# Two-layer warp kernel: one pass of maximum per two groups of keys, loads begun in the sweep before, four banks of sums, map stores waited for one by one

## The diff under test

- Store of the far map: its own semaphore count and its own wait, issued after the halo loads; more blank steps before each wait for a map store (ScalarE 3 to 8 or 7), VectorE's blanks moved by 1, 2 and 4; `far` is cleared later.
- Far rounds: the matmuls of groups g and g+1 add into the same bank before one maximum; the pass that drops losing keys compares each key with both groups (256 columns in place of 128).
- The loads of the first two tiles (and, from sweep 2 on, of the first two half tiles of table rows and gates) of the next sweep are issued at the end of the sweep before; a mixing sweep waits for GpSimd's last index work before it loads table rows. Tile buffers are numbered with a shift for this.
- Sums of sweeps 4 and 5 go round four banks (4, 5, 2, 3) in place of two; the far rounds of unit 3 wait for the rows that are under way.
- The pace of the index steps in sweep 1 is 0.5 per row in place of 0.42.

```diff
-                dve.wait_ge(s_codest, (u + 1) * 16 * 4)
-                yield from piece(V.memset(far, 0.0))
-                yield from blanks(5 * cuts)
+                yield from blanks(5 * cuts + 1)
                 dve.wait_ge(s_halo, (u + 1) * 16 * 6)
...
+                dve.wait_ge(s_farst, u * 16 * 4 + 16 * 2)
+                yield from piece(V.memset(far, 0.0))
...
-                        link(V.tensor_scalar(eqm[g % 2], ps[:, bank, at:at + PX], tgt[:, g:g + 1], None, ALU.is_equal))
-                        link(V.scalar_tensor_tensor(eqm[g % 2], ps[:, bank, at + PX:at + 2 * PX], src[:, g:g + 1], eqm[g % 2],
+                        link(V.tensor_scalar(eqm[g % 2], ps[:, bank, 0:2 * PX], tgt[:, g:g + 1], None, ALU.is_equal))
+                        link(V.scalar_tensor_tensor(eqm[g % 2], ps[:, bank, 2 * PX:4 * PX], src[:, g:g + 1], eqm[g % 2],
                                                     ALU.is_gt, ALU.mult, accum_out=lose[:, g:g + 1]))
...
-                        for h in range(TBLK // 2):
+                        for h in range(TBLK // 2) if g % 2 else ():
...
                             V.tensor_tensor(far[:, g // 8, two], far[:, g // 8, two], ps[0:TROWS, two, 0:W], ALU.max).then_inc(s_max, 1)
...
-                yield from blanks(2)
+                yield from blanks(4)
                 dve.wait_ge(s_farld, (u + 1) * 16 * 2)
...
-                    yield from blanks(2 * BLANKS)
+                    yield from blanks(2 * BLANKS + 4)
...
-                    act.dma_start(farmap[i].rearrange("(b e) -> b e", b=BLK), each(s1m)[i]).then_inc(s_codest, 16)
-                yield from blanks(3)
-                act.wait_ge(s_codest, (u + 1) * 16 * 4)
+                yield from blanks(8)
+                act.wait_ge(s_codest, (u + 1) * 16 * 2)
...
                 yield
+                for i in range(2):
+                    act.dma_start(farmap[i].rearrange("(b e) -> b e", b=BLK), each(s1m)[i]).then_inc(s_farst, 16)
+                yield from blanks(8)
+                act.wait_ge(s_farst, u * 16 * 4 + 16 * 2)
...
-                            nc.tensor.matmul(acc, h[0][:, b * TROWS:(b + 1) * TROWS], h[2], start=True, stop=False)
-                            nc.tensor.matmul(acc, h[1][:, b * TROWS:(b + 1) * TROWS], h[3], start=False, stop=True).then_inc(s_put, 1)
+                            nc.tensor.matmul(acc, h[0][:, b * TROWS:(b + 1) * TROWS], h[2], start=g % 2 == 0, stop=False)
+                            nc.tensor.matmul(acc, h[1][:, b * TROWS:(b + 1) * TROWS], h[3], start=False, stop=g % 2 == 1).then_inc(s_put, 1)
...
+            SB = 4 if listed else 2
+            def slot(t):
+                return (t + shift) % FR
+            def sums(r):
+                return (4, 5, 2, 3)[r % SB]
...
+                        next_tile(0)
+                        if mixing:
+                            sp.wait_ge(s_sxp, (u_mix + 1) * H)
+                            sp.wait_ge(s_path, u_idx)
                             alone(sp, "sp")
+                            ahead = strips_of(mixed)
+                            for j in range(2):
+                                load_rows(mixed, j, 3 if mixed >= 2 else 2, ahead)
+                        next_tile(1)
...
-                        if m >= 2:
-                            pe.wait_ge(s_y, R - 1)
+                        if m >= SB:
+                            pe.wait_ge(s_y, R - SB + 1)
...
-                            nc.tensor.matmul(ps[:, 4 + r % 2, 0:W], minus[:, :], tile(t)[:, r * W:(r + 1) * W], start=True, stop=False)
+                            nc.tensor.matmul(ps[:, sums(r), 0:W], minus[:, :], tile(t)[:, r * W:(r + 1) * W], start=True, stop=False)
...
-        sweep(0, None, 0, None)
-        sweep(1, None, 1, 0, pace=0.42, spell=99)
-        sweep(2, 0, 2, 1, spell=11)
-        sweep(3, 1, 3, 2, pace=1.15, spell=3)
-        sweep(4, 2, None, 3, pace=1.15)
-        sweep(5, 3, None, None)
+        sweep(0, None, 0, None, follows=(None, 1, 4, 2))
+        sweep(1, None, 1, 0, pace=0.5, spell=99, shift=2, follows=(0, 2, 4, 0), begun=(2, 0))
+        sweep(2, 0, 2, 1, spell=11, follows=(1, 3, 4, 2), begun=(2, 0))
+        sweep(3, 1, 3, 2, pace=1.15, spell=3, shift=2, follows=(2, None, 3, 0), begun=(2, 2))
+        sweep(4, 2, None, 3, pace=1.15, follows=(3, None, 3, 2), begun=(2, 2))
+        sweep(5, 3, None, None, shift=2, begun=(2, 2))
```

More of the change, by code:

```diff
@@ L287, in build @@
         iota = part(W, 128, F16)
-        eqm = [part(PX) for _ in range(2)]
+        eqm = [part(2 * PX) for _ in range(2)]
         small = part(16 * 13).rearrange("p (a b) -> p a b", b=16)
@@ L381, in build @@
         s_gatest = sem("s_gatest")
+        s_path = sem("s_path")
         s_found = sem("s_found")
@@ L384, in build @@
         steps = {"v": 0}
-        tabled = [0]
+        tabled, rowed = [0], [0]
         s_less, less = sem("s_less"), [0]
@@ L610, in vector @@
                             dve.wait_ge(s_bcast, o * 8 + g // 2 + 1)
-                        bank, at = g // 2 % 2, g % 2 * 2 * PX
-                        link(V.tensor_scalar(eqm[g % 2], ps[:, bank, at:at + PX], tgt[:, g:g + 1], None, ALU.is_equal))
-                        link(V.scalar_tensor_tensor(eqm[g % 2], ps[:, bank, at + PX:at + 2 * PX], src[:, g:g + 1], eqm[g % 2],
+                        bank = g // 2 % 2
+                        link(V.tensor_scalar(eqm[g % 2], ps[:, bank, 0:2 * PX], tgt[:, g:g + 1], None, ALU.is_equal))
+                        link(V.scalar_tensor_tensor(eqm[g % 2], ps[:, bank, 2 * PX:4 * PX], src[:, g:g + 1], eqm[g % 2],
                                                     ALU.is_gt, ALU.mult, accum_out=lose[:, g:g + 1]))
@@ L634, in vector @@
                             one_hot(g + 1)
-                        for h in range(TBLK // 2):
-                            i, two = g * (TBLK // 2) + h, slice(2 * h, 2 * h + 2)
-                            dve.wait_ge(s_put, o * (16 * TBLK) + 2 * i + 2)
+                        for h in range(TBLK // 2) if g % 2 else ():
+                            i, two = g // 2 * (TBLK // 2) + h, slice(2 * h, 2 * h + 2)
+                            dve.wait_ge(s_put, o * (16 * TBLK) + g * TBLK + 2 * h + 2)
                             if i >= 2:
-                                dve.wait_ge(s_max, o * (8 * TBLK) + i - 1)
+                                dve.wait_ge(s_max, o * (4 * TBLK) + i - 1)
                             V.tensor_tensor(far[:, g // 8, two], far[:, g // 8, two], ps[0:TROWS, two, 0:W], ALU.max).then_inc(s_max, 1)
-                    dve.wait_ge(s_max, o * (8 * TBLK) + 8 * TBLK)
+                    dve.wait_ge(s_max, o * (4 * TBLK) + 4 * TBLK)
                 step(V.memset(cnt, 0.0), "fartable")
@@ L790, in scalar @@
                 yield from after(act, clock, "halo")
-                for i in range(2):
-                    act.dma_start(farmap[i].rearrange("(b e) -> b e", b=BLK), each(s1m)[i]).then_inc(s_codest, 16)
-                yield from blanks(3)
-                act.wait_ge(s_codest, (u + 1) * 16 * 4)
+                yield from blanks(8)
+                act.wait_ge(s_codest, (u + 1) * 16 * 2)
                 for i in range(2):
@@ L813, in scalar @@
                     act.dma_start(cols32, const["c_cols"]).then_inc(s_cols, 16)
-                yield from blanks(3)
-                act.wait_ge(s_farst, (u + 1) * 16 * 2)
+                yield from blanks(7)
+                act.wait_ge(s_farst, (u + 1) * 16 * 4)
                 for i in range(2):
@@ L839, in tensor @@
                 nc.tensor.transpose(ps[0:1, 0, 0:128], small[:, 12, 2:3], ident[:, :]).then_inc(s_pe, 1)
-                yield from after(pe, clock, "octs0")
+                if u < 3:
+                    yield from after(pe, clock, "octs0")
+                else:
+                    while clock[0] < born["octs0"]:
+                        yield
+                    pe.wait_ge(s_v, mark["octs0"])
+                    pe.wait_ge(s_y, rowed[0])
                 if tabled[0]:
@@ L851, in tensor @@
                         for e in range(2):
-                            g, at = 2 * h + e, e * 2 * PX
+                            g, at = 2 * h + e, e * PX
                             nc.tensor.matmul(ps[:, h % 2, at:at + PX], tgt[:, g:g + 1].to_broadcast([128, PX]), ident[:, :],
                                              start=True, stop=True)
-                            last = nc.tensor.matmul(ps[:, h % 2, at + PX:at + 2 * PX], src[:, g:g + 1].to_broadcast([128, PX]),
+                            last = nc.tensor.matmul(ps[:, h % 2, at + 2 * PX:at + 3 * PX], src[:, g:g + 1].to_broadcast([128, PX]),
                                                     ident[:, :], start=True, stop=True)
@@ L861, in tensor @@
                         for b in range(TBLK):
-                            i = g * TBLK + b
-                            if i >= 4 and b % 2 == 0:
-                                pe.wait_ge(s_max, o * (8 * TBLK) + i // 2 - 1)
```

(90 more changed lines are left out.)

## What the kernel has to compute

```python
center = jnp.einsum('nchw,oc->nohw', feature, w_center)
step = jax.nn.relu(jnp.einsum('nchw,oc->nohw', feature, w_step))
prob = jax.nn.sigmoid(jnp.einsum('nchw,oc->nohw', feature, w_prob))
offset = jnp.transpose(center * step, (0, 2, 3, 1)) * STRIDE
...
th = jnp.minimum(jnp.round(gh[None] + offset[..., 0]), h - 1)
tw = jnp.minimum(jnp.round(gw[None] + offset[..., 1]), w - 1)
tgt = jnp.mod((th * w + tw).reshape(n, h * w).astype(jnp.int32), h * w)
sample = jax.vmap(lambda idx: grid_flat.at[idx].set(grid_flat))(tgt).reshape(n, h, w, 2)
...                                   # every pixel writes its place to its target, the last one wins
sampled = _grid_sample_bilinear(feature, ngrid)
proped = sampled * prob + feature * (1.0 - prob)
return feature * prob + proped * (1.0 - prob)
```

## Baseline

| | |
|---|---|
| Time, median of 3 | 8455.55 us |
| Profiled execution: its own time | 8434.24 us |
| Profiled execution: span | 8432.4 us |
| Mean granted TensorE clock | 0.841 |
| TensorE (PE) busy | 6406.4 us, 76% |
| VectorE (DVE) busy | 5428.3 us, 64% |
| ScalarE (ACT) busy | 3576.5 us, 42% |
| GpSimd (POOL) busy | 4059.8 us, 48% |
| DMA, mean | 198 GB/s |

### Profiler output for the unedited kernel

The page is one execution under the profiler, slowest core; times in us unless marked ns, Lnnn a source line. Parts: engine busy times, 40 slices in busy tenths (PEclk is TensorE's granted clock), DMA queues, the critical chain, the costliest instruction groups (busy, mean ns, idle before and its releaser), DMA issues. The chain is left out here.

```text
span 8432.4 us, 94535 instructions
## 1 busy us (share of the span) xinstructions
PE 6406.4 (76%) x26004; PEld 2855.8 (34%) x26004; DVE 5428.3 (64%) x12569; ACT 3576.5 (42%) x7030; POOL 4059.8 (48%) x8264
## 2 busy tenths in 40 slices
PE   7875656477766997879958776789767737888887
PEld 3332322133322343334533333344433313333333
DVE  5327476275863532956688852967899824777776
ACT  5654424233222443323303334756416626554554
POOL 5547554454344243733405435744415345666664
PEclk9997888688987998889989888899987767676777
DMA  6885647566457787665605677665415545666665
GB/s 253 307 295 185 220 151 223 163 222 217 164 188 202 247 284 240 215 199 179 208 31 198 232 233 238 205 179 173 131 54 179 179 107 183 212 212 208 219 219 180
DMA packets 517215, 1673.06 MB, mean 198 GB/s; under 512 B 122776, under 2 KB 142739, under 8 KB 474988
## 3 DMA queue, kind: packets, MB, share of 16 engines
q1 hardware_dynamic: 214084, 827.28, 31.2%
q10 hardware_dynamic: 238152, 763.42, 24.1%
q0 software_dynamic: 64480, 76.57, 5.2%
HBM read 949.35 MB, written 727.71 MB: 199 GB/s over the span
## 5 line engine op out<-in xcount | busy, mean ns | idle before, releaser
L1084 DVE TENSOR_TENSOR ps<-ps,arena 128x400 f32<-128x400 f32 x1600 | 929.0, 581 | 1943.3 <-PE ps L1227 895.0
L1026 POOL TENSOR_TENSOR arena<-arena 128x32 f32<-128x32 f32 (+8 forms) x3082 | 948.5, 347 | 2253.3 <-PE ps L1249 2252.8
L1353 ACT ACTIVATE arena<-ps 128x400 f32<-128x400 f32 x1600 | 799.2, 500 | 2899.8 <-PE ps L1212 1018.3
L1219 PE MATMUL ps<-arena,minus 128*128 128x400 f32 x2800 | 1527.4, 631 | 272.1 <-DVE arena L1086 229.7
L1249 PE MATMUL ps<-arena,w_conv 128*10 128x400 f32 x3200 | 1366.8, 534 | 148.3 <-ACT arena L1311 72.7
L1192 POOL DMA_INDIRECT arena<-table,gidx x800 | 864.1, 1080 | 874.2 <-PE ps L1236 596.5
L1311 ACT ACTIVATE arena<-ps 10x400 f32<-10x400 f32 x1600 | 783.5, 491 | 1053.7 <-PE ps L1249 905.9
L1262 PE MATMUL ps<-ident,arena 128*128 128x128 f32 x5000 | 809.3, 302 | 478.0 <-ACT arena L1327 250.6
L1236 PE MATMUL ps<-arena 128*64 128x400 f32 x3200 | 910.1, 653 | 314.1 <-ACT arena L1367 197.7
L1227 PEld LDWEIGHTS ps<-ident,arena 100*128 100x128 f32 x6400 | 750.8, 159 | 980.0 <-issue 887.5
L1327 ACT ACTIVATE arena<-ps 128x512 f32<-128x512 f32 (+1 forms) x1400 | 729.2, 550 | 809.0 <-PE ps L1262 451.3
(11 more groups left out here) (211 smaller groups left out, 6613.1 us busy)
## 6 DMA issues: line engine op xcount, KB each, us to landing
arena<-x SPq DMA_DIRECT2D x200, 1600.0 KB
arena<-table SPq DMA_DIRECT2D x400, 800.0 KB
table<-arena ACTq DMA_DIRECT2D x400, 512.0 KB
y<-arena ACTq DMA_DIRECT2D x200, 800.0 KB
arena<-y SPq DMA_DIRECT2D x100, 1600.0 KB
out<-arena ACTq DMA_DIRECT2D x200, 800.0 KB
table<-arena ACTq DMA_DIRECT2D x200, 576.0 KB
conv<-arena ACTq DMA_DIRECT2D x800, 31.2 KB
```

The source lines that it names most:

```text
L1026: last = E.tensor_tensor(tmp[:, :, at:at + size], cols[:, :, y + to:end + to:step], cols[:, :, y:end:step], ALU.subtract)
L1084: V.tensor_tensor(d, d, g, ALU.mult).then_inc(s_mix, 1)
L1219: nc.tensor.matmul(ps[:, 4 + r % 2, 0:W], minus[:, :], tile(t)[:, r * W:(r + 1) * W], start=True, stop=False)
L1353: nc.scalar.activation(gate[r % 2], ps[:, 6 + r % GB, 0:W], ACT.Copy).then_inc(s_gcopy, 1)
```

## Measured

Faster: a run takes 1.7% less time than it did.

The changed kernel takes 8318.4 us (median of 8 runs, 8314.44 to 8342.79), against 8459.75 us before (8 runs beside them, 8442.65 to 8500.68): 141 us less, a ratio of 0.9833, 95% interval [0.9814, 0.9851]. The forecast of 8180 us had the side right and nearly twice the gain; the measured time lies in its range of 8060 to 8340, 22 us from the upper end. The profiled execution has a span of 8313.1 us.

The account below looks back on a forecast made before the run. Bound by TensorE's stream of rows with waits between it, VectorE and transfers, and by VectorE in far rounds. Terms 80 + 65 + 70 + 60 = 275 us off 8455 gave 8180 us, range 8060 to 8340.

Parts of the forecast that it names:

- The far rounds: In eight far rounds, halved maxima take 127 us off VectorE, wider comparisons add 33 us; 80 us taken as gain.
- Four banks: In sweeps 4 and 5, TensorE's first matmul of a row waits less for VectorE's earlier add: 70 us gain.
- First loads: At five sweep boundaries, opening table transfers of about 15.4 us leave the chain of waits: 65 us gain.
- Map stores: In VectorE's mix, spreading store waits over more rows returns a tenth of 634 us of waits: 60 us gain.
- The way to the other side: Added blanks and later clearing push index steps past the last row, TensorE idle: about 240 us, giving 8520 us.

## Afterwards

### Why the forecast had the side and half the size

**What made the kernel faster.** The far rounds, the stretches in which only TensorE and VectorE work and no row is under way. With their part of the change alone in the kernel before, the time fell from 8461 to 8398 us (ratio 0.9917), nearly half of the 141 us of the whole change, by shortening each of eight rounds from 73.6 to about 66.4 us. The rest came in three pieces that are small and less sure: the first loads about 30 us (8348 us without them), the map stores about 20 (8334 us without them, not told from none), the faster pace of the index steps in sweep 1 about 17 (8444 us with it alone). The four banks gave nothing that can be told from none (8325 us without them, 8318 with). By the ratios the five pieces are 70 + 36 + 23 + 18 + 1 = 148 us. That is near 141, but each piece is uncertain by 15 us or more, so the agreement is no proof that nothing is missing.

**The far rounds, 80 us forecast, 64 to 70 measured.** The mechanism was right: VectorE bound the round, no row ran beside it, halving the maxima shortened it. The forecast took 127 us off and put 33 on. In one round the maxima fell from 30.3 to 15.1 us of VectorE's time, and each of the 32 comparisons grew by 0.13 us, as forecast. Two things were over-sized. Number times mean length counts the overlap of neighbouring maxima twice: half of them is 127 us by that product and 121 by the busy time (242.5 us for all). And VectorE's busy time fell by 9.5 us a round, of which 2.0 us came back as idle time; most of that is one new wait of 1.9 us for TensorE's matmuls before VectorE writes a factor again. The 1.04 ns a column of the comparison fits the Trainium skill's page "VectorE: DVE Perf Modes", section "Why PSUM operands drop a tier", which has float32 operations with a PSUM operand run at the plain rate; the trace agrees, 352 to 485 ns for 128 columns more.

**Four banks, 70 us forecast, nothing measured.** This is the step that failed. The forecast priced it from TensorE's 229.7 us of waits for VectorE's add, and said in the same breath that "the one-hot factors and ScalarE's gate copies still tie the engines together". (The one-hot factor of a row is what TensorE multiplies the gathered columns by to put them in their places.) In the trace of the kernel before, 165 of the 229.7 us lie in sweeps 4 and 5, the two that got the banks, so it was not the place that was wrong. The ties were not priced, and they took all of it: with four banks TensorE's wait before the subtraction fell from 304 to 76 us and its wait for the one-hot factors rose from 314 to 585 us in the same rows, and the time stayed at 8318 us for 8325. The trace of the kernel before already had 314 us of waits at that later matmul. The one-hot factors have two buffers, so ScalarE may not begin the factors of row m + 2 until TensorE has done with row m, however many banks the sums have. With four buffers in sweep 5, made two rows ahead, the kernel took 8266 us, 52 us less, and sweep 5 took 1272 us, where all the kernels with two buffers took 1309 to 1327. There the wait for the factor fell from 151 to 5 us, but waits of 98 us for the gate copy and 72 us that the profile puts on nothing came up in its place: TensorE's idle time was 174 us of 1200 before and 181 of 1170 after. The gain came with a higher clock (mean 0.75 for 0.71), and why the clock rose is open. Whether the deeper ring would do as much with two banks of sums was not tried.

**First loads, 65 us forecast, about 30 measured.** The forecast took 15.4 us of sweep 5's opening transfer for each of five borders, a border being the time from the last row of a sweep to the first of the next. Where it was taken off, GpSimd's gathers stood right behind it: the first gathered columns land 15 us after the first gate matmul of sweep 5, and from the last row of sweep 4 over the first 25 rows of sweep 5 it is 125 us as against 123 before. The gathers even start later, 12.8 us behind the last row for 8.3, probably since the sweep before now ends with the loads. The borders of sweeps 0, 2 and 3 are 4 to 6 us shorter and that of sweep 4 is 7. A transfer on the chain of waits was priced at its full length, with no look at what ends next.

**Map stores, 60 us forecast, about 20 measured and not sure.** A tenth of VectorE's 634 us of waits for ScalarE and "remote" was a guess and no reading; those two waits are 590 us after the change. What a wait for a store costs where rows stand still behind it, and whether they catch it up, was not measured.

**What the forecast did not have.** The pace of sweep 1 was not named in it. Before, GpSimd's last scatters ran 58 us past everything else (1641 against 1583 us) at the end of the sweep; the pace alone cut the border from 96 to 33 us, and the rows of the sweep grew from 952 to 994 us. Two thirds of what was gained behind the rows was paid among them.

**The way to the other side** was index steps pushed past the last row by the added blanks, up to 8520 us. It did not happen: no border grew.

**How much of the hit was luck.** One of four terms was near its size, two came out at half or less and one at nothing, and a piece of 17 us was not in the sum. All misses but that last one went the same way; the range held the result because it was wide, not because the sum was right.

### What to carry to other kernels

When a wait is to be taken away by more buffers, list every ring that ties the same two engines within one step, and price the change by the next shallowest one: deepening one ring of several moves the wait to the next line. Then compare the engine's idle time as a whole, not the one wait: with the deeper ring one wait of 151 us was gone and the idle time was the same. A stretch in which only two engines work and all others are idle is worth its full length; find these first, as their gains are the ones that arrive. A transfer that heads the chain of waits is worth only what it sticks out over the one that ends next.

### What the runs showed of the hardware

In sweep 5 of the changed kernel TensorE is busy for 1026 of 1200 us, its waits for the factors are 77 with a mean of 2.0 us, and the clock still spends 58% of the time at 1.2 GHz; it falls 47 times, and in the 10 us ahead of a fall the longest pause of the engine was between 1.0 and 3.8 us, 2.0 in the middle case. Rows begun at 2.4 GHz took 2.7 us on average and rows begun at 1.2 GHz 3.8 us (stretches of the trace's clock, divided by the rows begun in them), so the clock sets much of what a row costs there. With four one-hot buffers the figures were 2.6 and 3.8 us, and 50% of the time at 1.2 GHz. By these rates (an estimate from the two traces) the smaller share at 1.2 GHz alone is worth about 35 us over 400 rows, more than half of what sweep 5 gained.

The Trainium skill's page "TensorE: Matmul & The Clock Gate", section "HAM oscillation — how this bites in real kernels", describes a stream whose short bursts of matmuls with waits between them keep dropping the clock; there the waits are for transfers, here mostly for another engine. That the clock goes up and down in such a stream agrees; no run here shows that the changed waits raised it. The mean in the same stretch was 0.71 with two buffers of factors and 0.75 with four, and between 0.70 and 0.73 in the other six traces; with two banks of sums, a change that moved the time by nothing, it was 0.73.
